# Mixture-of-experts stage: expert tiles taken in pairs, the 176 hidden columns split as 128 + 48

## What was changed

Two tiles (two experts) are taken together, eight tiles per iteration of the loop. The 176 hidden columns are split as 128 + 48. In `up`, each tile's first 128 columns are computed with the whole array; the 48 columns of the two tiles are written to partitions 0 to 47 and 64 to 111 of one PSUM bank, issued in turns. In `down`, the contraction over 128 is done for each tile first, then the two contractions over 48, from partitions 0 to 47 and 64 to 111, in turns, into two banks. Silu is one instruction for both tiles' 128 columns and one for both 48s (112 partitions, 256 columns). TensorE's order is turn of both tiles of the next pair, up of this pair, down of the pair before. The second matrix's first 128 rows are packed behind the first matrix (2,432 bytes a partition, one transfer), its last 48 rows are a second transfer. Weights have eight tiles of buffer in place of four. Each partition takes two neighbouring rows of a tile (`(p o)` in place of `(o p)`), so rows are loaded and stored as 2,048 contiguous bytes a partition in place of two runs of 1,024. The DRAM buffer grows by 1,024 rows, and 1 MB more of it is zeroed.

```diff
 EXPERTS, EI, TOPK = 64, 176, 6
-EH = EI // 2
+EA, EB = P, EI - P
...
-LOOP_TILES = 4
+LOOP_TILES = 8
+PAIRS = LOOP_TILES // 2
+ROW_SLOTS = 4
...
+        sent = nc.dram_tensor("sent", (FAR + SPAN, DIM), F32).ap()
...
-        w1b, e = carve(r2, e, (LOOP_TILES, KC * EI))
-        eT, e = carve(r2, e, (2, 2 * ROWS))
-        hid, e = carve(r2, e, (2, 2 * ROWS))
+        wb, e = carve(r2, e, (LOOP_TILES, KC * EI + DIM))
+        eT, e = carve(r2, e, (2, 2 * 2 * ROWS))
+        hid_a, e = carve(r2, e, (2, 2 * ROWS))
+        hid_b, e = carve(r2, e, (2, ROWS))
...
-        eraw, e = carve(r1, 0, (LOOP_TILES, 2 * DIM))
-        ey, e = carve(r1, e, (2, 2 * DIM))
-        w2b, _ = carve(w2buf, 0, (LOOP_TILES, 2 * DIM), EH)
+        eraw, e = carve(r1, 0, (ROW_SLOTS, 2 * DIM))
+        ey, e = carve(r1, e, (4, 2 * DIM))
+        wc, _ = carve(w2buf, 0, (PAIRS, DIM))
...
         def experts_sp(sp):
-            last_it = last_step(sp)
-            sp.wait_ge(M["sent"], 16 * TILES * TOPK)
+            steps = steps_of(sp)
             def rows(it, j):
-                at = sp.value_load(tile_row[0:1, bass.ds(P + it * LT4 + j, 1)], min_val=0,
-                                   max_val=FAR - ROWS)
-                sp.wait_ge(M["tr"], LT4 * it + j + 1 - LT4 + START)
-                sp.dma_start(eraw[:, j, :].rearrange("p (o c) -> p o c", o=2),
-                             sent[bass.ds(at, ROWS), :].rearrange("(o p) c -> p o c", p=P))\
-                    .then_inc(loaded_rows[j], 16)
-
-            def weights(it, j):
-                e = sp.value_load(tile_row[0:1, bass.ds(it * LT4 + j, 1)], min_val=0, max_val=EXPERTS - 1)
-                sp.wait_ge(M["down"], LT4 * it + j + 1 - LT4 + START)
-                sp.dma_start(w1b[:, j, :], a["w1T"][bass.ds(e, 1), :, :]
-                             .rearrange("o p n -> p (o n)")).then_inc(loaded_tile[j], 16)
-                sp.dma_start(w2b[:, j, :], a["w2T"][bass.ds(e, 1), :, :]
-                             .rearrange("o p n -> p (o n)")).then_inc(loaded_tile[j], 16)
-
-            def step(it, with_next):
-                for j in range(LT4):
-                    weights(it, j)
-                    if j + 2 < LT4:
-                        rows(it, j + 2)
-                    elif with_next:
-                        rows(it + 1, j + 2 - LT4)
-
-            rows(0, 0)
-            rows(0, 1)
-            with sp.Fori(0, last_it) as it:
-                step(it, True)
-            step(last_it, False)
+                at = sp.value_load(tile_row[0:1, bass.ds(P + it * LT8 + j, 1)], min_val=0,
+                                   max_val=FAR + SPAN - ROWS)
+                sp.wait_ge(M["tr"], LT8 * it + j + 1 - ROW_SLOTS + START)
+                sp.dma_start(eraw[:, j % ROW_SLOTS, :], sent[bass.ds(at, ROWS), :].rearrange("(p o) c -> p (o c)", p=P))\
+                    .then_inc(loaded_rows[j % ROW_SLOTS], 16)
+
+            def weights(it, q, t):
+                j = 2 * q + t
+                e = sp.value_load(tile_row[0:1, bass.ds(it * LT8 + j, 1)], min_val=0, max_val=EXPERTS - 1)
+                if t == 0:
+                    sp.wait_ge(M["down"], PAIRS * it + q + 1 - PAIRS + START)
+                sp.dma_start(wb[:, j, :], a["waT"][bass.ds(e, 1), :, :]
+                             .rearrange("o p n -> p (o n)")).then_inc(loaded_pair[q], 16)
+                sp.dma_start(wc[HALF * t:HALF * t + EB, q, :], a["wcT"][bass.ds(e, 1), :, :]
+                             .rearrange("o p n -> p (o n)")).then_inc(loaded_pair[q], 16)
+
+            with sp.Fori(0, steps) as it:
+                for q in range(PAIRS):
+                    weights(it, q, 0)
+                    weights(it, q, 1)
+                    if q == 0:
+                        sp.wait_ge(M["sent"], 16 * TILES * TOPK)
+                    rows(it, 2 * q)
+                    rows(it, 2 * q + 1)
...
-                hold(pe, "pe", loaded_rows[j], 16 * it + 16)
-                hold(pe, "pe", M["trc"], LT4 * it + j - 1 + START)
+                slot = j % ROW_SLOTS
+                hold(pe, "pe", loaded_rows[slot], 16 * (LT8 // ROW_SLOTS) * it + 16 * (j // ROW_SLOTS) + 16)
+                hold(pe, "pe", M["trc"], LT8 * it + j - 1 + START)
                 for k in range(KC):
                     for half in range(2):
                         c = (2 * k + half) * P
                         last = nc.tensor.transpose(bank[j % 2][:, c:c + P],
-                                                   eraw[:, j, half * DIM + k * P:half * DIM + (k + 1) * P], ident)
+                                                   eraw[:, slot, half * DIM + k * P:half * DIM + (k + 1) * P], ident)
                 last.then_inc(M["tr"], 1)
-            def up(it, j):
-                hold(pe, "pe", loaded_tile[j], 32 * it + 32)
-                pe.wait_ge(M["trc"], LT4 * it + j + 1 + START)
-                pe.wait_ge(M["hid"], LT4 * it + max(0, j - 1) + START)
-                for c in range(2):
+            def tokens(q, t, k):
+                c = (KC * t + k) * ROWS
+                return eT[:, q % 2, c:c + ROWS]
+
+            def up(it, q):
+
+                hold(pe, "pe", loaded_pair[q], 64 * it + 64)
+                pe.wait_ge(M["trc"], LT8 * it + 2 * q + 2 + START)
+                pe.wait_ge(M["hid"], LT8 * it + 2 * q - 1 + START)
+                for t in range(2):
                     for k in range(KC):
-                        last = nc.tensor.matmul(bank[2 + j % 2][0:EH, c * ROWS:(c + 1) * ROWS],
-                                                w1b[:, j, k * EI + c * EH:k * EI + (c + 1) * EH],
-                                                eT[:, j % 2, k * ROWS:(k + 1) * ROWS],
+                        last = nc.tensor.matmul(bank[2][:, t * ROWS:(t + 1) * ROWS],
+                                                wb[:, 2 * q + t, k * EI:k * EI + EA], tokens(q, t, k),
                                                 start=(k == 0), stop=(k == KC - 1))
                 last.then_inc(M["up"], 1)
-
-            def down(it, j):
-                pe.wait_ge(M["hid"], LT4 * it + j + 1 + START)
-                pe.wait_ge(M["ey"], LT4 * it + max(0, j - 1) + START)
+                pe.wait_ge(M["hid"], LT8 * it + 2 * q + START)
+                for k in range(KC):
+                    for t in range(2):
+                        last = nc.tensor.matmul(bank[3][HALF * t:HALF * t + EB, 0:ROWS],
+                                                wb[:, 2 * q + t, k * EI + EA:(k + 1) * EI], tokens(q, t, k),
+                                                start=(k == 0), stop=(k == KC - 1))
+                last.then_inc(M["up"], 1)
+
+            def down(it, q):
+
+                pe.wait_ge(M["hid"], LT8 * it + 2 * q + 1 + START)
+                pe.wait_ge(M["ey"], LT8 * it + 2 * q - 2 + START)
+                to = bank[4 + 2 * (q % 2)], bank[5 + 2 * (q % 2)]
+                for t in range(2):
+                    for half in range(2):
+                        c = t * ROWS + half * P
+                        nc.tensor.matmul(to[t][:, half * DIM:(half + 1) * DIM], hid_a[:, q % 2, c:c + P],
+                                         wb[:, 2 * q + t, KC * EI:KC * EI + DIM], start=(half == 0), stop=False)
+                pe.wait_ge(M["hid"], LT8 * it + 2 * q + 2 + START)
                 for half in range(2):
-                    for c in range(2):
-                        last = nc.tensor.matmul(bank[4 + j % 2][:, half * DIM:(half + 1) * DIM],
-                                                hid[0:EH, j % 2, c * ROWS + half * P:c * ROWS + (half + 1) * P],
-                                                w2b[:, j, c * DIM:(c + 1) * DIM],
-                                                start=(c == 0), stop=(c == 1))
+                    for t in range(2):
+                        r = slice(HALF * t, HALF * t + EB)
+                        last = nc.tensor.matmul(to[t][:, half * DIM:(half + 1) * DIM],
+                                                hid_b[r, q % 2, half * P:(half + 1) * P], wc[r, q, :],
+                                                start=False, stop=(half == 1))
                 last.then_inc(M["down"], 1)
             def step(it, with_next):
-                for j in range(LT4):
-                    up(it, j)
-                    if j + 2 < LT4:
-                        turn(it, j + 2)
+                for q in range(PAIRS):
+                    if q + 1 < PAIRS:
+                        turn(it, 2 * q + 2)
+                        turn(it, 2 * q + 3)
                     elif with_next:
-                        turn(it + 1, j + 2 - LT4)
-                    if j:
-                        down(it, j - 1)
-                down(it, LT4 - 1)
+                        turn(it + 1, 0)
+                        turn(it + 1, 1)
+                    up(it, q)
+                    if q:
+                        down(it, q - 1)
+                down(it, PAIRS - 1)
...
+
             with act.Fori(0, steps) as it:
```

(113 more changed lines are left out.)

## The computation

```python
probs = jax.nn.softmax(x @ gate_w.T, axis=-1)
topk_w, topk_idx = jax.lax.top_k(probs, 6)
topk_w = topk_w / jnp.sum(topk_w, axis=-1, keepdims=True)
combine = jnp.sum(jax.nn.one_hot(topk_idx, 64, dtype=x.dtype) * topk_w[..., None], axis=1)
h = jax.nn.silu(jnp.einsum('th,eih->tei', x, experts_w1))     # experts_w1: 64 x 176 x 256
y = jnp.einsum('tei,ehi->teh', h, experts_w2)                 # experts_w2: 64 x 256 x 176
routed_out = jnp.einsum('teh,te->th', y, combine)
```

## The kernel as it stood

| | us |
|---|---|
| median of 3 runs | 1440.57 (1440.38 to 1440.59) |
| the profiled execution | 1440.46 |
| its span | 1438.6 |
| TensorE busy | 1276.1 (89%) |
| VectorE busy | 830.4 (58%) |
| ScalarE busy | 461.9 (32%) |
| GpSimd busy | 379.2 (26%) |

### One profiled run, no edit

How to read it: one execution, slowest core, us unless ns; L and a number is a source line. 1 busy time by engine, 2 the same in 40 slices (tenths; PEclk the granted TensorE clock), 3 DMA queues, 4 the chain that set the end, 5 groups by cost and what they waited for, 6 DMA issues and landing times.

```text
span 1438.6 us, 19498 instructions
## 1 busy us (share of the span) xinstructions
PE 1276.1 (89%) x6002; PEld 817.7 (57%) x6002; DVE 830.4 (58%) x2107; ACT 461.9 (32%) x1038; POOL 379.2 (26%) x464
## 2 busy tenths in 40 slices
PE   5599999989999899988959999999267889899988
PEld 4356665555665456555538888887143546456454
DVE  1556766777678857784423333333567666776541
ACT  0255525543444335442201111111042332433411
POOL 0033103252324413351420000000648164240300
PEclk9799999999999999999979999999678999999999
DMA  9999999999500100012136777775212011000000
GB/s 314 413 410 408 410 409 408 409 396 391 223 1 31 59 0 2 13 59 76 65 113 188 224 227 228 226 229 170 88 45 70 18 44 60 22 23 15 1 15 15
DMA packets 107610, 234.39 MB, mean 163 GB/s; under 512 B 12400, under 2 KB 61200, under 8 KB 107152
## 3 DMA queue, kind: packets, MB, share of 16 engines
q1 hardware_dynamic: 80912, 191.50, 36.6%
q0 software_dynamic: 9216, 25.18, 5.4%
q10 hardware_dynamic: 17408, 16.78, 3.4%
HBM read 66.70 MB, written 166.72 MB: 162 GB/s over the span
## 4 chain that ended last, share of the span: by engine, by line
PE 73%; DVE 18%; issue 3%; ACT 2%; POOL 1%; DMA 1%; another core or an unknown queue 1%; ACTq 0%; DVEq 0%; POOLq 0%; SPq 0%
PE bank L1232 8%; PE bank L1243 8%; PE bank L537 6%; PE bank L563 4%; PE bank L625 4%; PE bank L498 4%; PE bank L499 4%; PE bank L546 4%; PE bank L1474 3%; PE bank L1463 3%; DVE negmax L839 3%; PE bank L1457 3%; DVE r L850 2%; PE bank L1618 2%; PE bank L1508 2%
## 5 line engine op out<-in xcount | busy, mean ns | idle before, releaser
L697 ACT ACTIVATE r<-bank,negmax 128x128 f32<-128x128 f32 (+3 forms) x256 | 135.1, 528 | 179.4 <-DVE negmax L839 173.6
L537 PE MATMUL bank<-r 128*128 128x512 f32 (+3 forms) x512 | 184.2, 443 | 0.0
L839 DVE TENSOR_REDUCE negmax<-bank 128x1 f32<-128x128 f32 (+3 forms) x256 | 124.1, 485 | 50.1 <-PE bank L538 47.6
L546 PE MATMUL bank<-tables,r 128*128 128x128 f32 x640 | 117.7, 284 | 21.2 <-DVE r L850 20.1
L934 POOL TENSOR_TENSOR r<-r,tables 128x256 f32<-128x256 f32 x56 | 42.2, 753 | 329.5 <-ACT r L680 329.3
L1152 POOL DMA_INDIRECT w2buf<-sent,slots x48 | 49.3, 1027 | 296.1 <-ACTq L1288 275.2
L1232 PE MATMUL bank<-r 128*88 128x256 f32 x512 | 122.4, 382 | 3.0 <-DVE r L1299 3.0
L1144 POOL DMA_INDIRECT sent<-r,slots x96 | 94.0, 979 | 115.9 <-ACT r L697 52.9
L1243 PE MATMUL bank<-w2buf,r 88*128 88x256 f32 x512 | 118.5, 379 | 0.0
L546 PEld LDWEIGHTS bank<-tables,r 128*128 128x128 f32 x640 | 75.2, 145 | 76.0 <-issue 36.1
L1280 ACT ACTIVATE r<-bank 88x512 f32<-88x512 f32 x64 | 38.0, 593 | 219.6 <-PE bank L1232 219.6
(11 more groups left out here) (257 smaller groups left out, 2284.0 us busy)
## 6 DMA issues: line engine op xcount, KB each, us to landing
sent<-gath SPq DMA_DIRECT2D x8, 16384.0 KB, 90.5
r<-sent SPq DMA_DIRECT2D x64, 256.0 KB, 3.2
sent<-r ACTq DMA_DIRECT2D x64, 256.0 KB, 3.2
r<-w1T_dram SPq DMA_DIRECT2D x64, 176.0 KB
w2buf<-w2T_dram SPq DMA_DIRECT2D x64, 176.0 KB
r<-w_o_dram SPq DMA_DIRECT2D x1, 2048.0 KB, 14.3
x<-x_dram SPq DMA_DIRECT2D x1, 2048.0 KB, 19.8
out_dram<-x SPq DMA_DIRECT2D x4, 512.0 KB, 2.9
```

Source lines behind the costliest of these rows:

```text
L537: nc.tensor.matmul(at[:, 0:n], QT[g % 2][:, h, i * P:(i + 1) * P], KT[:, 0:n], start=True, stop=False)
L546: last = nc.tensor.transpose(bank[TRANS[u % 2]][:, j * P:(j + 1) * P], prob[:, u % 4, j * P:(j + 1) * P], ident)
L697: nc.scalar.activation(prob[:, u % 4, 0:(i + 1) * P], bank[SCORE[u % 4]][:, 0:(i + 1) * P], ACT.Exp, bias=negmax[:, u:u + 1], scale=1.0, a ...
L839: nc.vector.tensor_reduce(negmax[:, u:u + 1], bank[SCORE[u % 4]][:, 0:(i + 1) * P], axis=AX.X, op=ALU.max, negate=True).then_inc(A["max"], 1)
```

## A guess before measuring

TensorE was taken to bound the expert stage; pairs at 6.28 us in place of 7.80 save 1.52 x 32 = 49 us, less 2 us given back, from 1440.6 us, giving 1393 us, range 1385 to 1412.

## Timing with the edit

New time over old: 1.0044, so close to no change.

| | before | after |
|---|---|---|
| median of 16 runs, us | 1441.43 (1439.16 to 1446.04) | 1448.75 (1442.21 to 1452.61) |
| ratio | | 1.0044, 95% interval 1.003 to 1.0059 |
| the profiled execution, us | 1440.46 | 1444.34 |
| its span, us | 1438.6 | 1442.1 |
| TensorE busy, us | 1276.1 | 1252.7 |

What follows compares the result with a forecast made beforehand.

Steps and rivals of the forecast that it cites:

- the stage stays on TensorE: Expert stage: DMA busy 2.96 us per tile against a new 3.14 us of TensorE, so TensorE still bounds, with little room.
- the pair's sum: Expert loop: a pair costs 0.88 + 1.73 + 0.97 + 1.73 + 0.97 = 6.28 us in place of 7.80.
- overlap, in both directions: Expert up and down: 48-column matmuls overlap as in attention, down's row halves assumed alike; 1418 us if down alone doesn't.
- The estimate of 0.97 us for eight MATMUL records: Expert stage, 48s: eight records cost about 0.97 us in place of 1.73, at attention's 0.12 us each against 0.216.
- the forecast had allowed 2 us: Ends of the expert loop: 2 us given back for last copies and stores, and two turns before the first up.
- rows in packets twice as long should need less time of the DMA engines: Expert stage row transfers: same bytes in packets twice as long should need less than 2.96 us of DMA per tile.
- The case that the prediction held for slower: Expert stage: pairs don't overlap at all and DMA engines, with the doubled loop body, hold TensorE up; 1446 us, chance 0.04.

## Afterwards

### Why the prediction was wrong

The forecast was 1393 us, a gain of 47; measured were 1448.75 against 1441.43 us, a loss of 0.44% (0.3 to 0.59).

**The main cause: TensorE waits for rows, by the order of one queue.** The step that failed is the overlap of loads and work: the prediction said that the stage stays on TensorE, since the DMA engines need 2.96 us a tile and TensorE 3.14. It compared throughputs and did not follow when a load can be issued. In the changed kernel SyncE issues, for each pair, four weight loads and then two row loads. The weights of pair n wait for the down of pair n - 4 to free their buffer (SyncE waited 44.8 us so), and the rows wait with them, though their own buffer came free 5.75 us earlier, when the transposes of pair n - 2 ended (854.70 for 860.45 us of the trace). From the end of that down to the rows' issue SyncE needs 3.6 us (860.45 to 864.02), the rows then land in 3.75 us behind 704 KB of weights, and the transposes that need them start at 868.15: 7.70 us, more than the 6.7 us of work (one pair) that TensorE has meanwhile. At the next such place it was 9.6 us (875.23 to 884.80). The chain goes this way once in two pairs, which take 15.7 us on average in place of 13.5; TensorE sat idle for 25.0 us inside the loop, in 22 waits. Transposes that come one tile at a time are also longer, 2 x 0.63 us for 1.02.

The kernel before had the same wait of weights for down (37.4 us on SyncE), and rows behind them. But it issued rows two tiles ahead, behind the weights of one tile: by the order on TensorE, 3.90 + 3.90 + 1.73 = 9.5 us of work lay between the down that freed the weights' buffer and the transposes that needed the rows. The change cut that to 6.7 us and put twice the weights ahead.

With nothing changed but the rows issued ahead of the weights, the changed kernel took 1416.75 us, 0.9782 of the kernel before where it had been 1.0044: the order of six transfers is worth 2.6%, 38 us (31 to 45 by the ends of the two intervals). In the profiled executions the loop takes 216.9 us for 247.5, 30.6 less. The changed kernel's profiled execution, 1444.34 us, lies 4.4 us below its median; what makes the others longer is not shown. The DMA engines were no limit: with rows first the DMA share rose from 0.75 to 0.86 and 259 GB/s, with TensorE never idle. Of the 56 us between the forecast and the measured time this is 38; about 14 more are the pair's sum and 5 the part behind the loop, both below.

**Right: the 48-column and 48-row matmuls (the 48s) of two tiles overlap, in both directions.** The estimate of 0.97 us for eight MATMUL records came from attention's matmuls of 64 columns. Measured are 1.00 us for up, where the two lie in different columns of the array, and 1.06 to 1.09 for down, where they lie in different rows, which no row of the trace before had shown. With rows in time and both tiles' 48s in the same corner of the array they take 1.86 and 1.92 us, and the kernel 54 us more (1471.04 for 1416.75).

**Mis-sized: the pair's sum, 6.28 us, by 0.45 us, or 14 us in all.** It kept the other groups at their old lengths. In the runs turn takes 1.02 us (0.88 said), the matmuls of down over the 128 rows 1.92 (1.73), and the 48s 0.03 and 0.09 more than 0.97. A group with 48 rows or columns behind one with 128, or the reverse, gets its first weight load 0.33 to 0.40 us after the last load of the group ahead, at a cost of 0.13 to 0.19 us of TensorE's time, four times a pair. With the 48s not side by side the same sum comes to 8.45 us for the 7.80 of the kernel before; with 88 + 88 in the same pairing and order it is 7.79 again, and the kernel went from 1.0159 to 1.0022 of the kernel before, 20 us. The Trainium skill, TensorEngine Tiling (Array Packing), Key Properties, states it: "Mode switching requires drain". The traces agree, and give it the price of 0.13 to 0.19 us a switch.

**How the loss adds up in the profiled executions.** With rows in time the loop takes 33.4 us less than before (250.3 to 216.9; 7.80 to 6.73 us a pair). The order of the queue takes 30.6 of these back, which leaves 2.8. The loop begins 0.5 us earlier. From its end to the first gather there are 5.0 us for 3.4, the last pair's two copies and stores; for these and the first transposes the forecast had allowed 2 us. Behind that the kernel is 5.2 us longer. The sum is the 3.5 us by which its span is longer.

**Not foreseen: about 5 us behind the loop.** From the first gather to the end take 431.6 us in the kernel before and 436.0 to 437.3 in the profiled executions of the four kernels with pairs, though their code there is the same; there is one such execution of each, and they were not all on one chip. In the changed kernel the pieces seen are the first projections of the second layer (0.9 us at a granted clock of 0.74 for 0.82, and 0.5 us at 1.00 in both), the last transposes at a granted clock of 0.50 for 1.00 (0.9 us, and as long, 1.98 us, in all four kernels with pairs), and one VectorE addition of 4.34 us beside two GpSimd operations. The addition is not the cause: in the three other kernels with pairs none takes over 2.43 us, and the part is as long. The kernel before pays nearly the same beside the same two GpSimd operations, where a VectorE product takes 4.06 us for 1.23. The Trainium skill, SBUF — State Buffer, Summary: rules for kernel authors, says that of a VectorE instruction with two SBUF inputs and a reading GpSimd the second to issue blocks until the first is done. The product agrees: it starts 0.8 us behind the first of the two GpSimd operations and ends 1.1 us behind the last. The addition agrees only in part: it ends 0.3 us behind GpSimd's, but it also starts 0.3 us ahead of the first of them. Where the 5 us come from as a whole was not isolated.

**The packets.** The prediction also said that rows in packets twice as long should need less time of the DMA engines. That found no support: from 770 to 950 us they carried 40.90 MB before, in 36347 packets and at a share of 0.75, and 46.94 MB with rows first, in 26280 packets and at 0.87. That is 3.3 us of all 16 engines for each MB in both. The length of packets alone was not tried.

**The case that the prediction held for slower,** 1446 us, was that the 48s don't overlap and the DMA engines hold TensorE up. The time was near by luck, the mechanism another: the array did overlap, and the engines had room.

### What to carry to other kernels

When a stage gets faster, write down for each load the event that lets it be issued and the event that needs it, and put the issue time, the bytes ahead of it and its landing between the two: here 7.70 us stood against 6.7, though the DMA engines were idle a quarter of the time, and the same wait had done no harm while 9.5 us lay between. A load goes out no earlier than all that stand ahead of it in the issuing engine's program, so put it ahead of those whose buffers come free later than its own. Small matmuls in different corners of the array paid here (1.72 us a pair), but count every change between 48 and 128 rows or columns on the way in and out.

### What the runs showed of the hardware

- fp32 matmuls of 48 columns to partitions 0 and 64 of one bank, and of 48 rows from partitions 0 and 64 into two banks, issued in turns, take 1.00 and 1.06 us for eight records of 256 moving columns; in one corner 1.86 and 1.92 us.
- A change between 128x128 and 128x48 or 48x128 costs TensorE 0.13 to 0.19 us each; between 128x88, 88x128 and 128x128 none is seen (groups of 0.87 and 1.73 us throughout).
- Beside two GpSimd operations on 128x1024 (3.76 us together), a VectorE product of 128x1024 takes 4.06 us for 1.23.
